# A graph attention kernel: the preparation spread over the blocks of the first table stage, and the tile ends turned by TensorE

**Profile.** How to read it: one execution, slowest core, us unless ns; L and a number is a source line. 1 busy time by engine, 2 the same in 40 slices (tenths; PEclk the granted TensorE clock), 3 DMA queues, 4 the chain that set the end, 5 groups by cost and what they waited for, 6 DMA issues and landing times. The chain is left out here.

```text
span 4717.9 us, 127104 instructions
## 1 busy us (share of the span) xinstructions
PE 3791.3 (80%) x28361; PEld 3418.0 (72%) x28361; DVE 3477.4 (74%) x12158; ACT 3189.2 (68%) x7475; POOL 3429.7 (73%) x3546
## 2 busy tenths in 40 slices
PE   4978788888887888778797887788877887878787
PEld 3867777777777777777776777777777777777777
DVE  3547777777777777777763777777777777777787
ACT  2457777777777777777533677777777777777774
POOL 3667777777777777777366777777777777777773
PEclk7979999999999999999899999999999999999998
DMA  6666666666666666666357666666666666666662
GB/s 178 264 209 186 196 196 196 192 194 189 195 195 194 191 192 195 196 191 196 93 190 255 182 195 195 192 192 189 194 194 190 188 195 193 192 187 195 196 195 68
DMA packets 743862, 898.30 MB, mean 190 GB/s; under 512 B 125226, under 2 KB 597918, under 8 KB 742814
## 3 DMA queue, kind: packets, MB, share of 16 engines
q1 hardware_dynamic: 586014, 464.57, 32.2%
q0 software_dynamic: 155136, 423.83, 31.4%
q10 hardware_dynamic: 1792, 0.10, 0.0%
HBM read 795.86 MB, written 92.18 MB: 188 GB/s over the span
## 5 line engine op out<-in xcount | busy, mean ns | idle before, releaser
L691 POOL DMA_INDIRECT edge_kv<-kv_table,edge_ix x3232 | 3102.9, 960 | 958.5 <-issue 903.5
L898 DVE TENSOR_TENSOR acc<-acc,bank 128x128 f32 x3232 | 919.3, 284 | 207.0 <-PE bank L818 66.4
L813 PE MATMUL bank<-edge_onehot,edge_msg 128*128 128x128 f32 x6464 | 960.5, 303 | 102.9 <-DVE edge_msg L889 102.0
L711 ACT ACTIVATE edge_dist<-ramp,edge_ix 128x128 bf16<-128x128 f32 x3232 | 1021.8, 390 | 0.0
L813 PEld LDWEIGHTS bank<-edge_onehot,edge_msg 128*128 128x128 f32 x6464 | 862.1, 211 | 132.1 <-issue 112.8
L784 PE MATMUL bank<-edge_spread,edge_qw 128*128 128x128 f32 x6464 | 920.4, 288 | 24.7 <-DMA edge_qw<-queries 23.0
L800 PE MATMUL bank<-edge_prod,head_sum 128*128 128x128 f32 x6464 | 919.1, 294 | 0.3
L784 PEld LDWEIGHTS bank<-edge_spread,edge_qw 128*128 128x128 f32 x6464 | 833.1, 202 | 43.5 <-ACT edge_spread L725 24.0
L800 PEld LDWEIGHTS bank<-edge_prod,head_sum 128*128 128x128 f32 x6464 | 823.7, 203 | 18.2 <-DVE edge_prod L882 0.7
L792 PE MATMUL bank<-ident,edge_kv 128*128 128x128 f32 x3232 | 526.0, 288 | 280.4 <-DMA edge_kv<-kv_table,edge_ix 278.8
L882 DVE TENSOR_TENSOR edge_prod<-bank,edge_qe 128x512 f32<-128x512 f32 x808 | 553.9, 685 | 151.2 <-PE bank L792 105.9
(11 more groups left out here) (142 smaller groups left out, 3844.3 us busy)
## 6 DMA issues: line engine op xcount, KB each, us to landing
edge_qw<-queries SPq DMA_DIRECT2D x3232, 64.0 KB
edge_pl<-places SPq DMA_DIRECT2D x202, 512.0 KB
kv_table<-tab_rows SPq DMA_DIRECT2D x100, 768.0 KB, 3.5
edge_kv<-kv_table,edge_ix POOLq DMA_INDIRECT x3232
edge_em<-edge_masks SPq DMA_DIRECT2D x202, 192.5 KB
queries<-tab_q_rows SPq DMA_DIRECT2D x50, 128.0 KB, 3.2
edge_tm<-tile_masks SPq DMA_DIRECT2D x202, 4.0 KB
ntype_i<-in_node_type SPq DMA_DIRECT2D x1, 3125.0 KB, 11.8
```

What stands on the lines that cost most here:

```text
L691: pool.indirect_dma_start(kv[ch.tri][:, j, :], None, table[:, :], bass.IndirectOffsetOnAxis(ap=ix[ch.tri][:, j:j + 1], axis=0)).then_inc(s ...
L711: last = a.activation(dist[q % 2][:, k, :], ramp[:, :], ACT.Abs, bias=rel[:, j:j + 1], scale=-1.0)
L813: last = t_.matmul(ag_ps[q % 2][:, k * TE:(k + 1) * TE], msg[:, q * QT + k, :], onehot[ch.par][:, q * QT + k, :], start=True, stop=True)
L898: v.tensor_tensor(acc[:, bass.ds(at[j], TE)], acc[:, bass.ds(at[j], TE)], ag_ps[q % 2][:, k * TE:(k + 1) * TE], ALU.add).then_inc(s["added ...
```

**Old kernel.**

- median of 3 executions: 4718.16 us (4717.84 to 4720.32)
- the profiled execution, its own time: 4719.7 us
- its span in the trace: 4717.9 us
- mean granted TensorE clock: 0.918 of full
- TensorE matmuls busy: 3791.3 us (80%)
- VectorE busy: 3477.4 us (74%)
- ScalarE busy: 3189.2 us (68%)
- GpSimd busy: 3429.7 us (73%)

**Computes.**

```python
def hgt_layer(x, ntype, src, dst, etype, Wk, Wq, Wv, Wa, pri, Watt, Wmsg, skip):
    k, q, v = (typed_linear(x, ntype, W).reshape(n, H, HD) for W in (Wk, Wq, Wv))
    k_e, q_e, v_e = k[src], q[dst], v[src]
    for t in range(ET):
        m = (etype == t)[:, None, None]
        kw = kw + jnp.where(m, jnp.einsum('ehd,hdo->eho', k_e, Watt[:, t]), 0.0)
        mv = mv + jnp.where(m, jnp.einsum('ehd,hdo->eho', v_e, Wmsg[:, t]), 0.0)
    a = jnp.sum(kw * q_e, axis=-1) * pri.T[etype] / SQRT_D
    attn = segment_softmax(a, dst)
    h = segment_sum((mv * attn[:, :, None]).reshape(-1, H * HD), dst)
    alpha = jax.nn.sigmoid(skip)[ntype][:, None]
    return typed_linear(h, ntype, Wa) * alpha + x * (1.0 - alpha)
# h = x; h = hgt_layer(h, ...) for both layers; out = layernorm(x + h)
```

**Modification.** The block of the preparation is gone; a class `Prepare` holds its pieces, and the first layer's table stage calls them in its own block. SyncE loads x in 7 parts and the node types in 5 (two buffers instead of one), each ahead of the store of some table block; the edge lists are loaded ahead of the stores of blocks 0, 1 and 2, and the results of the preparation are stored ahead of those of blocks 14, 18 and 21. In the first layer SyncE's loop over blocks is written out. TensorE turns two groups of x (four tiles each) ahead of the first block, and then at most two groups behind the projection of a block: x in even blocks up to 20, the tile ends in block 9, and the edge rows and places in blocks 10 to 22. They go through banks 6 and 7. ScalarE copies each group back behind its copy of kv. VectorE casts node types in blocks 1, 6, 11 and 16 and takes one of the remaining pieces behind each block from block 4 on. The first and last node of each tile are taken from SBUF by VectorE, turned by one TensorE transpose, stored as 26 rows of 128 values, and read back from there in block 13. x is loaded into acc, which is cleared behind the last turn of x, ahead of GpSimd's last scaling group. TensorE no longer waits for the scaled transform weights ahead of its first projection, but ahead of its first transform.

In the diff the old preparation is left out (it is shown above), with the declarations of tiles and semaphores and what only moved.

```diff
@@ -129,7 +129,7 @@
...
-    dst_pad = nc.dram_tensor("dst_pad", [TILES, TE], I32).ap()
+    tile_ends = nc.dram_tensor("tile_ends", [2, NG * P], I32).ap()
...
@@ -158,9 +158,6 @@
...
-        prepare(nc, sb, sem, banks, x, src, dst, etype, ntype, x_t, ntype_b, edge_ix, windows, ident,
-                ramp, tile_sel, head_sel, head_rep, head_exp, head_sum, lane, dst_pad, places, edge_masks,
-                tile_masks)
...
@@ -171,7 +168,13 @@
...
         for l in range(L):
-            tables(nc, l, node_sems, banks, x_t, acc, ntype_b, Wk, Wq, Wv, pri, Watt, Wmsg, Wa, skip, w_h, table, queries)
+            with ExitStack() as first:
+                prep = None
+                if l == 0:
+                    prep = Prepare(nc, lambda n, shape, dt: sb(n, shape, dt, first), sem, banks, x, src, dst, etype, ntype, x_t, acc,
+                                   ntype_b, edge_ix, windows, ident, ramp, tile_sel, head_sel, head_rep, head_exp, head_sum, lane,
+                                   tile_ends, places, edge_masks, tile_masks)
+                tables(nc, l, node_sems, banks, x_t, acc, ntype_b, Wk, Wq, Wv, pri, Watt, Wmsg, Wa, skip, w_h, table, queries, prep)
...
@@ -180,192 +183,273 @@
...
-def prepare(nc, sb, sem, banks, x, src, dst, etype, ntype, x_t, ntype_b, edge_ix, windows, ident, ramp,
-            tile_sel, head_sel, head_rep, head_exp, head_sum, lane, dst_pad, places, edge_masks, tile_masks):
...
+XP = 8
+X_PARTS = -(-XT // XP)
+NTP = 5 * NB
+NT_PARTS = NBLK // 5
+def turn_plan():
+    plan = {b: [] for b in range(-1, NBLK)}
+    plan[-1] = [("x", 0), ("x", 1)]
+    for g in range(2, NT_GROUPS):
+        plan[2 * (g - 2)].append(("x", g))
+    plan[9].append(("ends", 0))
+    for g in range(NG):
+        plan[10 + g].append(("edges", g))
+    return plan
+TURNS = turn_plan()
+TURN_AT = {what: n for n, what in enumerate(w for b in range(-1, NBLK) for w in TURNS[b])}
+CASTS = {1: 1, 6: 2, 11: 3, 16: 4}
...
+class Prepare:
...
+        self.x_in = acc[:, 0:XT * D].rearrange("p (b f) -> p b f", f=D)
+        self.ends = sb("ends", [P, 2, NG], F32)
+        self.ends_t = sb("ends_t", [2 * NG, P], I32)
+        self.ends_taken, self.ends_out = sem("ends_taken"), sem("ends_out")
...
+    def load_x(self, sp, part):
+        b0, b1 = part * XP, min(XT - 1, (part + 1) * XP)
+        if b0 < b1:
+            sp.dma_start(self.x_in[:, b0:b1, :], self.x[b0 * P:b1 * P, :].rearrange("(b p) f -> p b f", p=P)).then_inc(self.x_loaded[part], 16)
+        if part == X_PARTS - 1:
+            sp.dma_start(self.x_in[0:XR, XT - 1, :], self.x[(XT - 1) * P:N, :]).then_inc(self.x_loaded[part], 16)
...
+    def load_ntype(self, sp, part):
+        if part >= 2:
+            sp.wait_ge(self.ntype_cast, part - 1)
+        n0, n1 = part * NTP, min(N, (part + 1) * NTP)
+        sp.dma_start(self.ntype_i[part % 2][:, 0:n1 - n0],
+                     self.ntype[n0:n1].rearrange("(a n) -> a n", a=1).to_broadcast([P, n1 - n0])).then_inc(self.ntype_in[part % 2], 16)
...
+    def load_edges(self, sp, k):
+        if k == 0:
+            sp.wait_ge(self.filled, 3)
+        g = (NG - 1) * P
+        tile, a = ((self.dst_i, self.dst), (self.src_i, self.src), (self.et_i, self.etype))[k]
+        sp.dma_start(tile[:, 0:NG - 1, :], a[0:g * TE].rearrange("(g p e) -> p g e", p=P, e=TE)).then_inc(self.edges_in, 16)
+        sp.dma_start(tile[0:FULL - g, NG - 1, :], a[g * TE:FULL * TE].rearrange("(p e) -> p e", e=TE)).then_inc(self.edges_in, 16)
+        sp.dma_start(tile[FULL - g:FULL - g + 1, NG - 1, 0:REST], a[FULL * TE:E].rearrange("(p e) -> p e", p=1)).then_inc(self.edges_in, 16)
...
+    def sp_block(self, sp, b):
...
+        if b % 4 == 0 and b // 4 + 2 < X_PARTS:
+            self.load_x(sp, b // 4 + 2)
+        if b in (2, 7, 12):
+            self.load_ntype(sp, (b + 8) // 5)
+        if b < 3:
+            self.load_edges(sp, b)
+        if b == 11:
+            sp.wait_ge(self.put, TURN_AT["ends", 0] + 1)
+            sp.dma_start(tile_ends.rearrange("k (g p) -> (k g) p", p=P), self.ends_t[:, :]).then_inc(self.ends_out, 16)
+        if b == 13:
+            sp.wait_ge(self.ends_out, 16)
+            sp.wait_ge(self.ident_step, 5)
+            firsts = tile_ends[0:1, 0:TILES].rearrange("a (c t) -> (a c) t", t=CT)
+            lasts = tile_ends[1:2, 0:TILES].rearrange("a (c t) -> (a c) t", t=CT)
+            sp.dma_start(first_i[:, :], firsts).then_inc(self.ends_in, 16)
+            sp.dma_start(last_i[:, 1:CT + 1], lasts).then_inc(self.ends_in, 16)
+            with self.nc.allow_non_contiguous_dma(reason="one node of each chunk, once"):
+                sp.dma_start(last_i[1:NCH, 0:1], lasts[0:NCH - 1, CT - 1:CT]).then_inc(self.ends_in, 16)
+            sp.dma_start(self.windows[0:1, :], tile_ends[0:1, 0:TILES]).then_inc(self.windows_in, 16)
+        if b == 14:
+            sp.wait_ge(self.places_made, 1)
+            sp.dma_start(self.places[0:g, :].rearrange("(g p) m -> p g m", p=P), self.rel_h[:, 0:NG - 1, :]).then_inc(self.masks_out, 16)
+            sp.dma_start(self.places[g:TILES, :], self.rel_h[0:GL, NG - 1, :]).then_inc(self.masks_out, 16)
+        if b == 18:
+            sp.wait_ge(self.prep, 15)
+            sp.dma_start(self.edge_masks[0:g, :].rearrange("(g p) m -> p g m", p=P), self.masks[:, 0:NG - 1, :]).then_inc(self.masks_out, 16)
+            sp.dma_start(self.edge_masks[g:TILES, :], self.masks[0:GL, NG - 1, :]).then_inc(self.masks_out, 16)
+        if b == 21:
+            sp.wait_ge(self.rows_made, 9)
...
+    def pool_first(self, pool):
+        ident = self.ident
+        pool.memset(ident[:, :], 0.0).then_inc(self.ident_step, 1)
+        pool.wait_ge(self.ident_step, 1)
+        pool.affine_select(out=ident[:, :], in_=ident[:, :], compare_op=ALU.not_equal, fill=1.0,
+                           base=0, pattern=[[-1, P]], channel_multiplier=1).then_inc(self.ident_made, 1)
+        for tile, value in ((self.dst_i, N), (self.src_i, 0), (self.et_i, 0)):
+            pool.memset(tile[:, NG - 1, :], value).then_inc(self.filled, 1)
...
+        pool.memset(self.x_t[:, N:NPAD], 0.0).then_inc(self.pad_zero, 1)
+        pool.memset(self.ntype_b[:, N:NPAD], 0.0).then_inc(self.pad_zero, 1)
...
+    def cast(self, dve, part):
+        n0, n1 = part * NTP, min(N, (part + 1) * NTP)
+        dve.wait_ge(self.ntype_in[part % 2], 16 * (part // 2 + 1))
+        self.nc.vector.tensor_copy(self.ntype_b[:, n0:n1], self.ntype_i[part % 2][:, 0:n1 - n0]).then_inc(self.ntype_cast, 1)
...
+    def dve_rest(self, dve):
...
+        v.tensor_reduce(self.tile_sel[:, :], self.ident[:, :].rearrange("p (t h) -> p t h", h=H), X_AXIS, ALU.add).then_inc(self.sels, 1)
+        v.tensor_reduce(self.head_sel[:, :], self.ident[:, :].rearrange("p (t h) -> p h t", h=H), X_AXIS, ALU.add).then_inc(self.sels, 1)
+        yield
+        dve.wait_ge(self.edges_in, 16 * 9)
+        v.tensor_copy(self.ends[:, 0, :], self.dst_i[:, :, 0]).then_inc(self.ends_taken, 1)
+        v.tensor_copy(self.ends[:, 1, :], self.dst_i[:, :, TE - 1]).then_inc(self.ends_taken, 1)
+        v.tensor_copy(dst_f[:, :, :], self.dst_i[:, :, :]).then_inc(prep, 1)
+        yield
+        v.scalar_tensor_tensor(self.row_f[:, :, :], self.src_i[:, :, :], float(ET), self.et_i[:, :, :], ALU.mult, ALU.add).then_inc(prep, 1)
+        yield
+        dve.wait_ge(prep, 1)
+        first = dst_f[:, :, 0:1].to_broadcast([P, NG, TE])
+        last = dst_f[:, :, TE - 1:TE].to_broadcast([P, NG, TE])
+        d = dst_f[:, :, :]
+        v.tensor_tensor(rel_f[:, :, :], d, first, ALU.subtract).then_inc(prep, 1)
+        yield
+        dve.wait_ge(prep, 3)
+        v.tensor_copy(self.rel_h[:, :, :], rel_f[:, :, :]).then_inc(self.places_made, 1)
+        yield
+        v.memset(masks[:, :, M_A:M_A + TE + 1], -BIG).then_inc(prep, 1)
+        v.memset(masks[:, :, M_AM:M_AM + 1], 0.0).then_inc(prep, 1)
+        v.memset(masks[:, :, M_DM + TE:M_W], 0.0).then_inc(prep, 1)
+        yield
+        v.tensor_tensor(masks[:, :, M_AM + 1:M_AM + TE], dst_f[:, :, 1:TE], dst_f[:, :, 0:TE - 1], ALU.is_equal).then_inc(prep, 1)
+        yield
+        v.tensor_tensor(masks[:, :, M_CM:M_CM + TE], d, first, ALU.is_equal).then_inc(prep, 1)
+        yield
+        v.tensor_tensor(masks[:, :, M_DM:M_DM + TE], d, last, ALU.is_equal).then_inc(prep, 1)
...
+        dve.wait_ge(prep, 9)
+        for to, of, n in ((M_A + 1, M_AM + 1, TE - 1), (M_C, M_CM, TE), (M_D, M_DM, TE)):
+            v.tensor_scalar(masks[:, :, to:to + n], masks[:, :, of:of + n], 1.0, BIG, ALU.subtract, ALU.mult).then_inc(prep, 2)
+        yield
...
+        dve.wait_ge(self.ends_in, 48)
...
+        v.tensor_tensor(goes_on[:, :], self.first_i[:, :], self.last_i[:, 0:CT], ALU.is_equal).then_inc(self.rows_made, 1)
...
+        yield
+        dve.wait_ge(self.rows_made, 3)
...
+        yield
+        dve.wait_ge(self.rows_made, 7)
+        v.tensor_scalar(rowm[:, 0:f], rowm[:, f:2 * f], 1.0, BIG, ALU.subtract, ALU.mult).then_inc(self.rows_made, 2)
...
```

(210 more changed lines are left out.)

170 lines of the change are left out of this document (removed).

**Predicted.** TensorE first waits for a preparation running alone, then bounds the 25 table blocks. Earlier start -66, turns +9.5 and DMA stalls +9 sum to -47.5 us, 4670.6 us; expected 4670, range 4655 to 4687.

**After the run.** The edit hardly moved the run time (-0.33%).

| | before | after |
|---|---|---|
| median of 8 executions | 4720.34 us (4717.17 to 4721.86) | 4706.1 us (4695.66 to 4711.2) |
| span of the profiled execution | 4717.9 us | 4706.7 us |

The ratio is 0.9967, with a 95% interval of 0.9958 to 0.9976: the kernel became 14 us faster. The forecast was 48 us, to 4670 us (4655 to 4687), and missed.

What follows compares the result with a forecast made beforehand.

Steps and rivals of the forecast that it cites:

- The earlier start: Ahead of the first table matmul: with the table block first, that matmul comes near 16 us instead of 82.14, 66 earlier.
- the 4 us that were put down for those loads: Ahead of the first table matmul: 1.15 MB of x and node types load before the weights, some 4 us.
- Turns and DMA: First table stage: 41 x and 27 edge and end transposes on TensorE add 9.5 us; delayed stores add some 9.
- 12 us against 6 of spare and 6 against 1.5: Table stores: 4.7 MB join the first three blocks' stores, 12 us; 2.4 MB of masks precede block 18's, 6 us.
- VectorE's pieces fit its idle time: Table blocks: VectorE has half its time free, so pieces up to 1.9 us a block add nothing.
- The edge stages keep their instructions: Edge stages, most of the time: the change acts on preparation and table stage only, so no change here.
- a loss of 0.3 us in each chunk: Edge stage entered in another phase: 202 chunks lose 0.3 us each, 60 us, giving 4731 us; chance of slower 0.03.

**Why the forecast of 48 us missed, with 14 measured.**

**Main cause.** The change removed 68 us from the front, where 66 were forecast, and gave 60 back. In the trace the first table stage grew by 39.6 us and the first edge stage by 20.7. Of the 39.6, 20.9 come from VectorE operations that GpSimd's work beside them lengthened, with what TensorE's waits for them brought on: with GpSimd's scaling left out of that stage it took 188.5 us instead of 209.4 (one execution). The other 18.7 are the added turns and transfers, forecast at 18.5. Most of the 20.7 is a second wait of VectorE at the top of the edge loop that depends on the position of its code in VectorE's program alone: 16 idle VectorE instructions ahead of the loop took it away and made the changed kernel 13 us faster (4693.15 against 4706.1), and 30 of them in the kernel before made that one 12 us slower (4732.5 against 4720.39).

**The earlier start: right.** It was argued that the first table matmul would come at 16 us instead of 82, since the loads of x and node types overlap those of the weights and the copy of x stands behind the gate exponential. It came at 14.2 us. Most of the difference is the 4 us that were put down for those loads: at the forecast's own rate of 0.39 MB a microsecond the 1.15 MB make 2.9 us, and in the trace the exponential came 2.1 us later behind the start of its block than before (11.4 us instead of 9.3).

**Turns and DMA, forecast at 9.5 and 9 us: the sum held by luck, both terms were mis-sized.** Without GpSimd's scaling the table stage was 18.7 us longer than the 169.8 before, against 18.5 forecast. How the 18.7 divide wasn't tried by a run. Estimated from the blocks of that run, the turns cost less than 0.14 us each: a block with edge turns takes 6.6 us, with x turns 6.8, with both 7.0, against 6.5; 11 blocks with x at some 0.35 and 13 with edges at some 0.15 make 5.8 us. Stores behind the big loads and the mask store took more than 9: blocks 3, 4, 19 and 20 alone are 13 us over 6.5 each (4.3 + 2.8 + 4.3 + 1.7), some 12 with their turns taken off. The forecast's own parts, 12 us against 6 of spare and 6 against 1.5, give 10.5 rather than 9.

**"VectorE's pieces fit its idle time": the first step that failed.** It was argued that VectorE was free half the time in the table stage, so that pieces of up to 1.9 us a block would cost nothing. That compared busy time with idle time, with durations that were measured while GpSimd did nothing. Before the change the three mask operations ran at 37.6 us, between GpSimd's memsets and its scaling, and took 0.62 us each. In the table stage of the changed kernel GpSimd scales x for 119 of 209.4 us, in operations of 2.9 to 5.6 us, and there they took 8.57 us together; one of the comparisons that make the masks took 4.57 us instead of 1.87. In this stage VectorE's 208 operations took 136 us together, and 95 with the scaling left out. The copies that empty TensorE's banks stand behind the mask operations in VectorE's order, and TensorE waited 7.49 us for them. After such waits its clock fell: 1.2 GHz for 30.6 us in this stage ahead of the last table blocks, against 10.2 us with the scaling left out. The Trainium skill, SBUF — State Buffer, "Who interferes with whom", states such a blocking: VectorE in a two-port mode, as a tensor_scalar can be, or with two SBUF inputs against a GpSimd operation that reads SBUF, is blocked for the whole of the GpSimd operation if that issued first. By that rule, the trace agrees: two of the three mask operations ended 0.49 us after a GpSimd operation that ran beside them, with GpSimd still all three take 0.62 us again, and VectorE's copies out of PSUM take 0.55 us with GpSimd and without. The trace of before had a sign of it: the operations that mask x_t by node type, 0.42 us in the median, reached 3.12 us in it, though TensorE did not wait for them.

**"The edge stages keep their instructions": the second.** They kept them, but not their place. At each jump back VectorE stands some 3.2 us before (3.3 after the change) and ScalarE 3.5 us in both kernels, from the end of their last work to the first instruction of the body. In the kernel before VectorE then goes on. In the changed kernel its program is 30 instructions longer ahead of the loop, and four instructions behind the loop's top it waits again: 1.88 us on average instead of 0.11, 15 times, 26.6 us in all, more than the 20.7 by which the stage grew. No semaphore that it waits for there had changed within the last 11 us. The two runs with fillers show that the position of VectorE's code alone makes this wait: with 16 instructions more in the changed kernel the step is 0.11 us, with 30 more in the kernel before it is 1.88. The Trainium skill, Runtime: NRT & Kernel Launch, "Instruction fetch mechanics", says that code comes in blocks of 16 KiB, 256 instructions, in sequence, and that a taken branch whose target isn't held forces a fetch of its block first. By that rule, the runs agree: 16 instructions more put a fixed boundary ahead of the loop's top, and the wait is gone; that the wait at this boundary is the fetch of the next block, and the longer one at the jump that of the target's, is inferred. The forecast named a loss of 0.3 us in each chunk as the strongest way to be wrong, from the phase of entry; the loss was 0.2 us a chunk, in the first edge stage alone, and the phase was not its cause: the kernel before with 30 fillers entered its edge stage at 251.8 us, as without them (251.9), and lost 16.4 us there. In the second edge stage the loop has another position and shows no second wait in either kernel.

**What stays open.** Moving the code took 17 us of the 20.7 out in one trace and 13 us in timed runs; the rest, 4 to 8 us, is about what edge stages differ between traces (the second edge stage, which shows no second wait in any run, took 2090.1 to 2096.0 us in five traces). The eight times of the changed kernel span 15.5 us; those of the kernel before span 4.7 in eight executions and 18.4 in thirteen later ones, so the scatter is no property of the change. What the lower clock alone cost in the table stage wasn't tried.

**What to carry to other kernels.**

Before a piece of VectorE work moves under another stage, ask what GpSimd does there, not only how busy VectorE is: in this kernel durations from a stretch where GpSimd is still did not hold beside GpSimd operations of 3 to 5 us, for bf16 tensor_scalar and for operations with two SBUF inputs, and everything behind them in VectorE's order waited too. Such pieces could be put where GpSimd waits, or spread one to a block; neither was tried here. After any change to code ahead of a hot loop, look at the sequencer's steps at the loop's top in both traces: a shift of 16 to 30 instructions moved this kernel by 12 to 13 us with no other change.

**What the runs showed of the hardware.**

- At a loop's top an engine can wait twice in one turn with no semaphore to wait for. With one place of VectorE's code the step four instructions behind the branch target took 1.88 us on average after a jump back and 0.47 us where the loop was entered without one; with the code 16 instructions further on it took 0.11 to 0.12 in both.
- A VectorE memset of one column took 0.06 us, and 30 of them ended within 0.43 us: a cheap way to move code.
- A bf16 tensor_scalar of 1664 columns took 0.62 us alone and, beside GpSimd's scaling, up to 4.88 us; a copy from PSUM beside the same work stayed at 0.55 us.
- Each time that TensorE's clock fell to 1.2 GHz inside the table stage, TensorE had just waited: ahead of the last blocks it ran at 1.2 GHz for 30.6 us in the changed kernel, and for 10.2 us with GpSimd's scaling left out.
